# Second factors of a compressed interaction network taken from DRAM in place of TensorE selections, and a top network in rounded passes

**Profiler page.** One profiled execution on the slowest core, in us unless ns is written; L12 is line 12 of the kernel. 1 busy time (PEld: TensorE's weight loads), 2 busy tenths in 40 slices (PEclk: granted clock), 3 DMA queues, 4 the chain that ended last, 5 costly groups with the idle time before them and its releaser, 6 DMA issues.

```text
span 269.4 us, 4824 instructions
## 1 busy us (share of the span) xinstructions
PE 242.7 (90%) x1736; PEld 183.7 (68%) x1736; DVE 188.9 (70%) x324; ACT 137.8 (51%) x267; POOL 113.6 (42%) x110
## 2 busy tenths in 40 slices
PE   4674757499998999999999999999999999999996
PEld 4674645155567556677777777787777888976695
DVE  1399992989994699997289999946988876510001
ACT  4950101446566575573568577565857564453202
POOL 4778850477777377777867676000000000000000
PEclk9955975569999999999999999999999999999999
DMA  3651000035504226121212112010101101010000
GB/s 82 171 161 17 6 9 0 5 69 115 140 11 92 65 34 178 18 30 19 47 14 27 20 18 29 6 18 4 24 6 22 18 6 19 7 26 2 0 0 3
DMA packets 31090, 10.36 MB, mean 38 GB/s; under 512 B 21098, under 2 KB 30346, under 8 KB 31066
## 3 DMA queue, kind: packets, MB, share of 16 engines
q1 hardware_dynamic: 27674, 9.17, 14.9%
q0 software_dynamic: 3392, 0.88, 3.9%
HBM read 7.41 MB, written 0.00 MB: 28 GB/s over the span
## 4 chain that ended last, share of the span: by engine, by line
PE 70%; DVE 18%; issue 4%; DMA 3%; ACT 2%; SPq 0%; DVEq 0%; ACTq 0%
PE s_bank L855 13%; PE b_bank L795 9%; PE l_bank L816 6%; PE l_bank L818 6%; PE l_bank L817 6%; PE l_bank L810 4%; PE g_bank L840 3%; DMA g<-small 3%; PE g_bank L841 3%; PE g_bank L842 3%; DVE z L627 3%; PE xi_bank L825 3%; PE b_bank L880 3%; PE turn_bank L751 2%; PE xi_bank L751 2%
## 5 line engine op out<-in xcount | busy, mean ns | idle before, releaser
L331 POOL DMA_INDIRECT feat<-tbl,ids_sb x106 | 113.4, 1070 | 52.8 <-DVE z L627 26.2
L627 DVE TENSOR_TENSOR z<-xa,b_bank 128x512 f32<-128x512 f32 (+1 forms) x112 | 75.9, 682 | 30.4 <-ACT xa L392 16.4
L438 ACT ACTIVATE z_hi<-z 128x512 fp32r<-128x512 f32 (+1 forms) x96 | 60.6, 631 | 31.1 <-DVE z L627 29.1
L641 DVE TENSOR_TENSOR z_lo<-z,z_hi 128x512 fp32r<-128x512 f32 x80 | 54.7, 685 | 0.0
L795 PE MATMUL b_bank<-xs,sel 117*128 117x512 bf16 (+1 forms) x112 | 45.3, 406 | 6.7 <-DVE z L627 4.7
L855 PE MATMUL s_bank<-g,w_sb 128*128 128x128 f32 x312 | 46.2, 277 | 0.0
L855 PEld LDWEIGHTS s_bank<-g,w_sb 128*128 128x128 f32 x312 | 41.8, 191 | 1.9 <-issue 1.3
L816 PE MATMUL l_bank<-z_hi,w_hi 128*128 128x512 f32 x80 | 37.9, 474 | 0.0
L446 ACT ACTIVATE g<-g_bank 128x320 f32<-128x320 f32 x64 | 27.6, 432 | 19.5 <-PE g_bank L842 19.0
L795 PEld LDWEIGHTS b_bank<-xs,sel 117*128 117x128 bf16 (+1 forms) x112 | 11.5, 103 | 38.1 <-issue 19.0
L818 PE MATMUL l_bank<-z_hi,w_lo 128*128 128x512 f32 x80 | 31.9, 398 | 0.0
(11 more groups left out here) (125 smaller groups left out, 317.1 us busy)
## 6 DMA issues: line engine op xcount, KB each, us to landing
diag<-xt SPq DMA_DIRECT2D x128, 20.0 KB
w_sb<-w SPq DMA_DIRECT2D x3, 832.0 KB
feat<-tbl,ids_sb POOLq DMA_INDIRECT x106, 2.4
wt_sb<-wt SPq DMA_DIRECT2D x2, 512.0 KB
g<-small SPq DMA_DIRECT2D x1, 859.4 KB
g<-small SPq DMA_DIRECT2D x1, 500.0 KB
w0p<-w_pair SPq DMA_DIRECT2D x1, 448.0 KB
w0m<-w_mirror SPq DMA_DIRECT2D x1, 448.0 KB
```

The costliest lines, as they stand in the source:

```text
L331: nc.gpsimd.indirect_dma_start(feat[:, bt % 2, 0, n * D:(n + 1) * D], None, tables[order[n]], bass.IndirectOffsetOnAxis(ids_sb[:, bt, orde ...
L438: nc.scalar.activation(z_hi[0:rows, s % RING, :], z[0:rows, at, :], ACT.Copy).then_inc(rounded, 1)
L627: nc.vector.tensor_tensor(target, xa[0:rows, bt % 2, c * CB:(c + 1) * CB, :].rearrange("p b d -> p (b d)"), b_bank[s % B_RING][0:rows, :], ...
L641: nc.vector.tensor_sub(low[first:rows, s % RING, :], z[first:rows, SPLITS[s] % Z_RING, :], z_hi[first:rows, s % RING, :].bitcast(f32)).the ...
```

**Old kernel.**

| what | value |
|---|---|
| time, median of 3 | 269.33 us (269.07 to 270.3) |
| profiled execution: its time, its span | 271.33 us, 269.4 us |
| busy TensorE matmul | 242.7 us (90%) |
| busy VectorE | 188.9 us (70%) |
| busy ScalarE | 137.8 us (51%) |
| busy GpSimd | 113.6 us (42%) |
| moved by DMA | 10.36 MB, mean 38 GB/s |
| mean granted clock of TensorE | 0.937 of full speed |

**Task.**

```python
e = jnp.stack([tbl_0[ids[:, 0]], ..., tbl_38[ids[:, 38]]], axis=1)   # 512 x 39 x 16
X0 = Xi = e
for W in [W0, W1]:                  # W0: 39*39 x 128, W1: 39*128 x 128
    z = jnp.einsum('bmd,bnd->bdmn', X0, Xi).reshape(512, 16, -1)
    Xi = jnp.einsum('bdp,po->bod', z, W)
    res.append(Xi)
z = jnp.sum(jnp.concatenate(res, axis=1), axis=-1)                    # 512 x 256
h = jnp.concatenate([z, dense_ctx], axis=1)
h = jnp.maximum(h @ W_top1 + b_top1, 0.0)
h = jnp.maximum(h @ W_top2 + b_top2, 0.0)
y = h @ W_top3
```

**Modification.**

- Each tile's features are widened to 117 columns (three copies, shifted by one), turned as fp32, and lie in `xa`. SyncE stores each turned chunk to DRAM four times over (`keep`), 319 KB a chunk, and fetches the second factors of the seven steps from there with a row stride of three (`fetch`), in pieces of one to two steps of 256 KB each, five steps ahead. The 0/1 matmuls, the three-way split of the features and the fill of `xa` through PSUM are gone.
- A step now has 117 rows. All seven steps of a chunk run as three rounded matmuls, but for two of each chunk in tile 0, which stay exact.
- Tiles 2 and 3 look up 10 features by one-hot matmul instead of 6, most of it between the first fourteen steps. GpSimd writes 192 columns of a pad between two gathers.
- `diag` is laid out so that each of its DMAs writes one contiguous piece per partition.
- For the first 384 batches the first two layers of the top network run as three rounded matmuls in place of each exact one.
- Layer 2 of the first three tiles is issued in groups of four steps' (tile 2: two steps') share.

```diff
+BLOCKS = P // F
+SHIFTS = F // 2 + 1
+PT = -(-SHIFTS // BLOCKS)
+XP = BLOCKS * F
+SHIFT0 = BLOCKS - 1
+WRAPS = [(0, 0, 2), (F, 1, 2), (2 * F - 1, 0, 1), (3 * F - 2, 0, 2)]
+ROUNDS = -(-(P + SHIFT0 + BLOCKS * (PT - 1)) // F)
...
-B_RING = 2
-DIRECT = [[1, 4], [2, 5], [], []]
+B_CUTS = [0, 2, 4, 6, PT]
+B_FIRST = 2
+B_LEAD = 5
+DIRECT = [[1, 4], [], [], []]
...
-LOOKS = [19, 19, 6, 6]
+LOOKS = [19, 19, 10, 10]
...
-XJ = 2
+XQ = 4
+XD = D // XQ
...
-        xs = sb("xs", [R, 2, P, D], bf16)
...
+        xb = sb("xb", [P, PT, CH], f32r)
...
-        diag = sb("diag", [P, 2, 2, SUBS, SB, GW], f32r)
+        diag = sb("diag", [P, 2, SB, 2, SUBS, GW], f32r)
...
+                        if sent:
+                            nc.gpsimd.memset(pad[:], 0.0).then_inc(rested, 1)
+                            pool.wait_ge(rested, sent)
...
+            def keep(i):
+
+                bt, c = divmod(i, CPT)
+                sp.dma_start(turned_x[bt, :, :, c * CH:(c + 1) * CH].rearrange("k n c -> n k c"),
+                             xa[0:F, bt % 2, c * CB:(c + 1) * CB, :].rearrange("p b d -> p (b d)").unsqueeze(1).broadcast_to(
+                                 [F, ROUNDS, CH])).then_inc(x_kept[i], 16)
+
+            def fetch(i, t, end, there):
+
+                bt, c = divmod(i, CPT)
+                rows = turned_x[bt].rearrange("k n c -> (k n) c")
+                first = rows[SHIFT0 + BLOCKS * t:SHIFT0 + BLOCKS * t + P, c * CH:(c + 1) * CH]
+                (row, _), (one, _) = first.ap
+                sp.dma_start(xb[:, t:end, :].bitcast(f32),
+                             bass.AP(first.tensor, first.offset, [[row, P], [BLOCKS * row, end - t], [one, CH]])
+                             ).then_inc(there, 16)
+
+            def fetch_part(i, k):
+
+                bt, c = divmod(i, CPT)
+                if i:
+                    sp.wait_ge(product, PT * (i - 1) + B_CUTS[k + 1])
+                if k == 0:
+                    sp.wait_ge(x_kept[i], 16)
+                fetch(i, B_CUTS[k], B_CUTS[k + 1], b_in[k])
...
+            features_there(sp, 0)
+            keep(0)
+            sp.wait_ge(x_kept[0], 16)
+            for t in range(B_FIRST):
+                fetch(0, t, t + 1, first_in[t])
+            for k in range(1, len(B_CUTS) - 1):
+                fetch_part(0, k)
...
+                for i in range(1, CHUNKS):
+                    for k, t in enumerate(B_CUTS[:-1]):
+                        if s == max(0, PT * i + t - B_LEAD):
+                            fetch_part(i, k)
...
-            def take_a(i):
-                bt, c = divmod(i, CPT)
-                act.wait_ge(*after(turn_filled, "a", i, 0))
-                k = fill["a", i, 0][0]
-                nc.scalar.activation(xa[:, bt % 2, c * CB:(c + 1) * CB, :],
-                                     turn_banks[k][:].rearrange("p (b d) -> p b d", d=D),
-                                     ACT.Copy).then_inc(turn_taken[k], 1)
...
+                mine = feat[:, bt % 2, :].rearrange("p (m d) -> p d m", d=D)
+                moved = feat_t[:, :, SHIFT0:XP - 1].rearrange("p d (j c) -> p j d c", j=BLOCKS)
+                first = max(lo, SHIFT0)
+                nc.scalar.activation(moved[:, :, :, first - SHIFT0:hi - SHIFT0],
+                                     mine[:, :, first:hi].unsqueeze(1).broadcast_to([P, BLOCKS, D, hi - first]),
+                                     ACT.Copy).then_inc(widened, 1)
+                if lo == 0:
+                    for to, n, end in WRAPS:
+                        nc.scalar.activation(feat_t[:, :, to:to + end - n], mine[:, :, n:end],
+                                             ACT.Copy).then_inc(widened, 1)
...
-            def rest_hi(bt, k):
...
-            def rest_mid(bt, k):
...
+                if i == 0 and t < B_FIRST:
+                    dve.wait_ge(first_in[t], 16)
+                elif t in B_CUTS:
+                    k = B_CUTS.index(t)
+                    dve.wait_ge(b_in[k], 16 * (i + (k > 0)))
                 nc.vector.tensor_tensor(target,
                                         xa[0:rows, bt % 2, c * CB:(c + 1) * CB, :].rearrange("p b d -> p (b d)"),
-                                        b_bank[s % B_RING][0:rows, :], ALU.mult).then_inc(product, 1)
+                                        xb[0:rows, t, :].bitcast(f32), ALU.mult).then_inc(product, 1)
...
+            def turn_x(bt, q):
+
+                turn_free("x", bt, q)
+                if bt and q == 0:
+                    pe.wait_ge(widened, widened_by(bt))
+                for d in range(XD):
+                    last = nc.tensor.transpose(turn_banks[2 + q % 2][0:XP, d * P:(d + 1) * P], feat_t[:, q * XD + d, :], id32[:])
+                last.then_inc(turn_filled[2 + q % 2], 1)
...
-            def select(s):
-
-                i, t = divmod(s, PT)
-                bt, c = divmod(i, CPT)
-                if s >= B_RING:
-                    pe.wait_ge(product, s - B_RING + 1)
-                if t == 0:
-                    features_there(i)
-                nc.tensor.matmul(b_bank[s % B_RING][0:ROWS[t], :], sel[:, t, 0:ROWS[t]], columns(bt, c),
-                                 start=True, stop=True).then_inc(selected, 1)
...
-                elif t == PT - 1:
-                    nc.tensor.matmul(bank[:], w0_rest[:], z_hi[0:REST_ROWS, slot, :],
-                                     start=False, stop=True).then_inc(l1_used, 1)
+                    nc.tensor.matmul(bank[:], w0p[0:rows, t, :], whole[(s - SPLITS[s]) % WHOLE][0:rows, :],
+                                     start=t == 0, stop=t == PT - 1).then_inc(l1_used, 1)
                 else:
-                    nc.tensor.matmul(bank[:], w0_hi[:, t, :], z_hi[:, slot, :], start=t == 0, stop=False)
-                    nc.tensor.matmul(bank[:], w0_hi[:, t, :], z_lo[:, slot, :], start=False, stop=False)
-                    nc.tensor.matmul(bank[:], w0_lo[:, t, :], z_hi[:, slot, :],
-                                     start=False, stop=False).then_inc(l1_used, 1)
+                    nc.tensor.matmul(bank[:], w0_hi[0:rows, t, :], z_hi[0:rows, slot, :], start=t == 0, stop=False)
+                    nc.tensor.matmul(bank[:], w0_hi[0:rows, t, :], z_lo[0:rows, slot, :], start=False, stop=False)
+                    nc.tensor.matmul(bank[:], w0_lo[0:rows, t, :], z_hi[0:rows, slot, :],
+                                     start=False, stop=t == PT - 1).then_inc(l1_used, 1)
...
+            def split_mlp1(k):
+
+                o = mlp_bank[k][:, 0:early]
+                h = slice(k * P, (k + 1) * P)
+                nc.tensor.matmul(o, wt1c_sb[:, h], dt_sb[:, 0:early], start=True, stop=False)
+                for j in range(2):
+                    nc.tensor.matmul(o, wt1_hi[:, j, h], zs_hi[:, j, :], start=False, stop=False)
+                    nc.tensor.matmul(o, wt1_hi[:, j, h], zs_lo[:, j, :], start=False, stop=False)
+                    last = nc.tensor.matmul(o, wt1_lo[:, j, h], zs_hi[:, j, :], start=False, stop=j == 1)
+                last.then_inc(mlp_mm, 1)
...
+                    nc.tensor.matmul(o, wt2_hi[:, kk, h], h1_hi[:, kk, :], start=kk == 0, stop=False)
+                    nc.tensor.matmul(o, wt2_hi[:, kk, h], h1_lo[:, kk, :], start=False, stop=False)
+                    last = nc.tensor.matmul(o, wt2_lo[:, kk, h], h1_hi[:, kk, :], start=False, stop=kk == H1T - 1)
...
+            for k in range(2):
+                turn_c(k)
+            for q in range(XQ):
+                turn_x(0, q)
+            for c in range(EARLY):
+                look_up(2, c)
...
+    for t in range(PT):
+        for p in range(XP):
+            n, m = (p % F + p // F) % F, (p + SHIFT0 + BLOCKS * t) % F
+            if (min(n, m), max(n, m)) not in seen:
+                seen.add((min(n, m), max(n, m)))
+                pairs[t, p] = n, m
```

More of the change, by code:

```diff
@@ L196, in build @@
         h2 = hidden[:, H1T * B:(H1T + H2T) * B].rearrange("p (k b) -> p k b", b=B)
-        y_sb = sb("y_sb", [1, B])
+        GATE = [0, 3 * P, B]
+        early = GATE[1]
+        xb_mem = xb[:, :, :].rearrange("p t c -> p (t c)")
+        wt1_lo = xb_mem[:, 0:2 * HID1].rearrange("p (k h) -> p k h", h=HID1)
+        wt2_lo = xb_mem[:, 2 * HID1:4 * HID1].rearrange("p (k h) -> p k h", h=HID2)
+        zs_hi, zs_lo = (xb_mem[:, 4 * HID1 + n * 2 * early:4 * HID1 + (n + 1) * 2 * early].rearrange(
+            "p (k b) -> p k b", b=early) for n in range(2))
@@ L205, in lodge @@
[L205 to L210, removed]
+        homes = {"g": g_mem, "xa": xa[:, :, :, :].rearrange("p k b d -> p (k b d)"),
+                 "w1": w1_sb[:, :, :].rearrange("p m o -> p (m o)"), "z": z[:, :, :].rearrange("p k c -> p (k c)"),
+                 "wt1": wt1_sb[:, :, :].rearrange("p k h -> p (k h)"), "wt2": wt2_sb[:, :, :].rearrange("p k h -> p (k h)")}
@@ L255, in build @@
         mlp_in = sem("mlp_in")
-        gathered = {key: sem(f"gathered{key[0]}_{key[1]}") for key in split_no}
```

(113 more changed lines are left out.)

533 lines of the change are left out of this document (241 added, 292 removed).

**Outcome.** New time over old: 1.179, so slower.

The kernel with the change took 321.45 us (median of 10 runs, 316.2 to 328.11), the kernel before 270.27 us (10 runs): ratio 1.179, 95% interval 1.174 to 1.184. The forecast was 253. The profile was taken of an execution of 323.67 us.

What follows compares the result with a forecast made beforehand. It took TensorE, busy nearly without a gap, to bound the steps before the change and VectorE next; savings of 8 us (steps), 5 (start) and 3 (top network) gave 269.3 - 8 - 5 - 3 = 253.3 us, range 244 to 264.

Steps and rivals of the forecast that it cites:

- 8 us less than before: Steps: sixteen chunks at some 10.9 us of VectorE time each, against 11.4 before, give about 8 us.
- The other two terms: Outside the steps: 5 us saved ahead of product 0 and 3 us in the top network.
- TensorE bounds the steps, and loses 21 us.: Steps: TensorE is busy nearly without a gap; without selection matmuls it loses some 21 us, not all expected as gain.
- 11.4 us as the length of a chunk: Steps before the change: chunk length, with product 0 at 48.7 us and the last put near 230.
- VectorE is next, 10.9 us a chunk.: Steps: VectorE limits next, 10.3 us a chunk with seven steps, some 10.9 with its small work.
- The start saves 5 us.: Ahead of product 0: matches leaving (5 us) and starting earlier (3), store and fetch costing 4, splitting gone; 5 us taken.
- The top network saves 2 to 3 us.: Top network: three rounded passes for an exact group's four save 2 to 3 us in all.
- If slower, then by bandwidth, with about 300 us.: Transfers: at only 138 GB/s, fetches and stores alone take 250 us, the kernel about 300; slower by over 0.5%: 0.13.
- The rate that the forecast asked for, 198 GB/s: Step transfers: a chunk of 10.9 us asks for about 198 GB/s, against 256 estimated at full share.

**Why the prediction was wrong.**

**What was measured, and its main cause.** The change made the kernel some 49 us slower (319 against 270.3 us, ratio 1.179; the median of all ten runs is 321.45). The main cause is that the fetches of second factors, the stores and the small `diag` transfers of layer 1's other branch share SyncE's one in-order queue. `diag` is issued behind fetches, one step ahead of the ScalarE copy that needs it landed, and lands some 3.7 us later. On the chain that ended last, the 225 us of the steps hold 31 us of SyncE issuing `diag` and 27 us of `diag` landing; in the kernel before neither is on it. ScalarE stood 38.5 us in nine waits for these transfers, and with a third buffer, which took that wait away, the kernel still took 311.5 us and TensorE stood 25.7 us for them instead. With the `diag` transfers left out behind chunk 1 the kernel took 298.0 us, 21 less. With all transfers kept, the fetches moved to ScalarE's queue and `diag` issued two steps earlier than its first part was, it took 302.3 us, 17 less, and ScalarE's waits for `diag` fell to 3.8 us. With `diag` merely set six steps earlier in the shared queue it took 359.8 us, since then SyncE stood 112.6 us for TensorE with the fetches behind it.

**The step that failed.** The forecast put the steps at 8 us less than before, from the busy time of TensorE and VectorE, checked the transfers against a rate only, and put at nothing what they wait for each other in their queue. The steps took 225.0 us instead of 182.6, 42.4 more. The other two terms had the wrong sign as well: the start was to save 5 us and lost 6.9, the top network 3 us and the part behind the last product grew by 3.0. These three add up to the 52.3 us between the two profiled executions.

How much of the queue's cost is waiting and how much is issuing was not separated. SyncE stood 43.7 us at fetches that wait for a product, but over the stretch that the chain shows best, 107.5 to 117.0 us, it issued twelve transfers without a pause, and they alone set when `diag` went out. The kernel before spent 5.1 us on issuing the eight of a chunk and had SyncE nowhere on its chain in the steps, with little else in that queue.

The Trainium skill, page "DMA: Bandwidth & Descriptors", section "Issuing engines are not separate DMA queues", says that transfers run on the same 16 DMA engines whichever engine started them, and that more issuing engines save only the sequencer's time, "which is usually small relative to the DMA itself". The shared engines agree with the run in which the fetches had left SyncE's queue: `diag` still took 4.5 and 4.6 us to land on the chain, no less than the 3.2 to 4.9 us in the shared queue. The small saving does not agree, and the measurement decides: here eight issues took 5 us and more against a landing of 3.7 us, and a second queue with the earlier `diag` was worth 17 us.

**"TensorE bounds the steps, and loses 21 us."** The selections did go, but the gain had hardly anywhere to show. The forecast took 11.4 us as the length of a chunk, the mean of the whole step phase (it read product 0 at 48.7 us from a row of the chain; it starts at 47.1). The starts of the products before show 8.7 to 9.9 us for chunks 0 to 2 and 4 to 6, 9.5 to 12.6 us for the later ones, and a stop at each end of a tile (83.7 to 89.8, 129.5 to 135.6, 178.1 to 184.2 us), where the next tile's features are turned. So inside the first two tiles VectorE had already set the rate, and little was to be gained there. Tile 3, with no next tile to turn, shows one: 44.2 us in the change as it is and 39.6 us without the later `diag` transfers, against 45.5 before.

**"VectorE is next, 10.9 us a chunk."** This term was mis-sized, to the cautious side, by reading the duration of one instruction, 0.68 us, as its cost in a row of them. Both kernels start products and remainders 0.60 us apart when nothing is missing, 1.2 us a step, which gives 7 x 1.2 + 0.6 + 0.3 = 9.3 us a chunk. It did not cause the miss: 9.3 us would have made the forecast lower still, and the mean chunk of after took 14.1 us. The lines of before show the 0.60 us (start, us):

```profile
63.72 0.69 DVE L641 TENSOR_TENSOR z_lo<-z,z_hi 128x512 fp32r<-128x512 f32 x1
64.32 0.68 DVE L627 TENSOR_TENSOR z<-xa,b_bank 128x512 f32<-128x512 f32 x1
64.92 0.69 DVE L641 TENSOR_TENSOR z_lo<-z,z_hi 128x512 fp32r<-128x512 f32 x1
```

**"The start saves 5 us."** It lost 6.9: product 0 starts at 54.0 us instead of 47.1. The forecast priced store and first fetch at 4 us; from the start of the store to product 0 they took 7.8. It left out GpSimd's pad and the widening. The chain shows the gathers of tile 0, with the pad between them, up to 39 us, and then in a row:

```profile
39.14 2.37 DMA feat<-tbl,ids_sb
41.54 0.62 ACT feat_t L508
42.29 3.33 PE x_bank L863 x16
45.65 0.44 DVE xa L690
46.16 3.75 DMA turned_x<-xa
...
50.78 8.18 DMA xb<-turned_x
```

The store alone takes 3.75 us, and the 8.18 us are those of a fetch that product 2 waits for, until 59.0 us, behind product 0. Leaving out the pad, measured on the kernel with the early `diag` transfers, saved 5.4 us, 3.5 of them ahead of product 0.

**"The top network saves 2 to 3 us."** From the first matmul of the early top network to layer 2 of the last tile it took 14.3 us instead of 15.5, a saving of 1.2 where 2 to 3 were forecast, and it began 12.7 us behind the last product instead of 8.5. Its inputs now have to be rounded and split first, 0.94 and 1.04 us on the chain. The stage behind the last product grew from 39.7 to 42.7 us.

**"If slower, then by bandwidth, with about 300 us."** The sign of this rival was right, its mechanism was not the main one. Fetching one eighth of the bytes gave 310.2 us in its one run, so the bytes cost some 9 of the 49 us. With `diag` cut as well, a small fetch saved 3.7 us more (298.0 to 294.3, the interval of the second spans about 2% of the time), but there GpSimd's gathers had become the limit. The rate that the forecast asked for, 198 GB/s, was reached: tile 1 of the change moved 207. The forecast tested the bytes against a rate and never asked for the order of issue: which transfers share the queue, what each waits for there, and who needs which one landed.

**What stays open.** With `diag` filled for two chunks only and one eighth of the bytes fetched, the kernel took 294.3 us, 24 above the kernel before. In that run's profiled execution, 18 us above the kernel before in span, the start holds 4.9 us, tile 0 10.6, the end 3.4, and tiles 1 to 3 are 1.0 us shorter. Its chain is GpSimd's gathers, with the pad between them, until 176.5 us, and the features of tile 3 are late by them; no run took the pad out there. Tile 0 keeps the first fetches, 13 one-hot matches that now stand between its steps, and a clock of 0.72 against 0.87; these were not separated. How much of the loss is the low clock as such was not tried either: tiles 0 and 1 of the change ran at 0.68 and 0.81 against 0.87 and 1.00 before, and no run changed the clock alone. The Trainium skill, page "TensorE: Matmul & The Clock Gate", section "What's actually happening", describes the lower level as the default that activity releases. The trace agrees, as TensorE's timeline of the kernel after shows (granted clock 0.63 from 107.5 to 114.6 us, 1.00 from there to 118):

```profile
107.51 0.60 PE L928 MATMUL g_bank<-diag,xit_hi 128*128 128x320 f32 x1 [6.35 <-ACT g L552]
...
108.45 0.63 PE L904 MATMUL l_bank<-z_hi,w_hi 117*128 117x512 f32 x1
108.87 0.63 PE L905 MATMUL l_bank<-z_lo,w_hi 117*128 117x512 f32 x1
...
114.67 0.40 PE L904 MATMUL l_bank<-z_hi,w_hi 117*128 117x512 f32 x1
114.91 0.39 PE L905 MATMUL l_bank<-z_lo,w_hi 117*128 117x512 f32 x1
```

TensorE stood 6.35 us. The rounded matmuls behind that stop start 0.42 us apart, those from 114.7 us on 0.24 us apart.

**What to carry to other kernels.**

Before a stream of transfers joins an in-order queue, write down for each transfer in it what it waits for there, how long the issues ahead of it take, when its buffer comes free and when its reader needs it landed. Here the small transfers behind the large ones cost more (21 us) than seven eighths of the large ones' bytes (9 us). Read the rate of a stage from start-to-start times inside one tile, not from the mean over stages nor from the duration of one instruction: the first hides stops that the change doesn't touch, the second hides overlap. When a transfer is moved within its queue and another one becomes late, as with the early `diag` here, suspect the queue, and try a second one. When two limits are cut at once, look at the chain again before reading what is left: here a third, the gathers, had taken their place.

**What the runs showed of the hardware.**

- Two VectorE instructions of 0.68 us each (512 columns, fp32) start 0.60 us apart when neither waits.
- A SyncE issue of 20 KB took 0.5 to 0.6 us, in the kernel after now and then up to 2.0 us. Eight for a chunk's `diag` took 5.1 us in a row in the kernel before and longer in the shared queue, more than the 3.7 us until the last one landed.
- The step phase of the kernel without the later `diag` transfers moved 161 to 227 GB/s in tiles 1 to 3, in its last tile with TensorE busy for the whole stretch at full clock.
- For 7 us at a stretch (107.5 to 114.6 us of the kernel after) the transfer engines were busy to 0.97 and moved 301 GB/s.
